# Loading edge features by the whole body instead of by the half, in the scatter stage of a four-layer graph kernel

## The chip, the cores and the metric

The kernel runs on one core of a Trainium2 chip. The metric is the time of one execution on the device in microseconds (us), lower being better. Runs of one kernel differ by some tenths of a per cent (below), so a time is given as the median of several runs.

## The reference

Four graph layers follow one another on 3125 nodes with 128 features and 103125 directed edges. Each layer normalises the nodes, applies a relu and adds the layer's result. The first layer is the one this change touches: it takes 64 features per edge through the lower part of `msg_w1`.

```python
src, dst = edge_index                       # 103125 edges
msg_input = concat([node_feats[dst], edge_feats], axis=1)      # 128 + 64 columns
h = leaky_relu(msg_input @ msg_w1 + msg_b1)
messages = h @ msg_w2 + msg_b2
aggregated = segment_sum(messages, src, num_segments=n)
h2 = leaky_relu(concat([node_feats, aggregated], axis=1) @ upd_w1 + upd_b1)
return h2 @ upd_w2 + upd_b2
# then: an attention layer, a GCN layer with mish, a mean layer with relu, over the same edges
```

## The kernel before

The kernel first sorts the edges: it counts them by pairs of node tiles (prologue), then writes one row of 132 floats for every edge (the 128 values of its features times the lower part of `msg_w1`, and four more) to its place in the table `sorted_rows` in device memory, and then reads this table tile by tile for the first layer; the other layers work on matrices of counts made on the way. The change lies in the writing of the rows, the scatter stage.

**Before the stage's rows can be written** the table has to hold zeros. SyncE issues 188 clearing DMAs (`sorted_rows<-zrow`, 528 KB each), 131 of them in the prologue and 57 at the start of the stage (L650). GpSimd waits for all of them (`s_zd`, L882).

**The stage's loops.** The edges lie as 128 partitions by 806 columns. One column is one row for each of 128 partitions. A half is CH = 13 columns, a body is K = 26 columns, and there are BODIES = 31 bodies. For one body the engines do this:

- SyncE loads the edge features (`ef`, from `in_edge_attr_dram`), in two body buffers that alternate. Each load is three DMAs: partitions 0 to 111 (L641), 112 to 126 (L642) and the last one, which is shorter at the end (L646). The loads of the first two bodies are issued by ScalarE at the start of the stage (L673 to L676). Before each load SyncE waits on `s_te`, the count of pairs of columns that TensorE has transposed.
- TensorE goes through 13 pairs of columns (`step`, L843): it transposes a pair (L849, `s_pet<-ident,ef`), and multiplies the transposed pair of before with the weights (`project`, L841). Before the pairs 0 and MEET = 6 it waits on the semaphore of the load (L846). Between the pairs it makes the transposed one-hots and the lookups for the next half (L810, L818, L831).
- ScalarE copies both products out of PSUM (`eT` at L708, `rows` at L692), and writes the four further values of a half's rows (L701 to L703). At L697 it waits until the rows of the body before, in the same half, have been scattered, because `rows` holds two halves.
- VectorE works out the position of each row (`begin`, `places`, `positions`).
- GpSimd issues one indirect DMA per column (L893, `sorted_rows<-rows,posi`), 806 in all, each writing 128 rows. It waits for positions, for the further values, and at the columns 0, 4 and 8 of a half for the projected pairs (L888 to L892).

The DMAs that read the table in the next stage are issued by ScalarE (L959); the change doesn't touch them.

Of the kernel before, what the change touches and what calls it, by code (L numbers as in the profile page):

```python
# [20 lines left out]
ds = bass.ds  # L21

P = 128
# [5 lines left out]
ED = 64  # L29
E = 103125  # L30
EC = -(-E // P)
# [47 lines left out]
def build(nc, x, src, dst, ea, et, w1, b1, w2, b2, u1, c1, u2, c2,  # L79
# [6 lines left out]
    with ExitStack() as top:  # L86
# [3 lines left out]
        def sem(name):  # L90
            return top.enter_context(nc.semaphore(name))
# [97 lines left out]
        with ExitStack() as srt:  # L189
# [378 lines left out]
            with ExitStack() as ctx:  # L568
                def sb2(name, shape, dt=F32):
                    return ctx.enter_context(nc.sbuf_tensor(name, shape, dt))  # L570
# [11 lines left out]
                ef = sb2("ef", [P, 2, 2, CH, ED])  # L582
# [22 lines left out]
                s_row = [[sem("s_row%d_%d" % (b, h)) for h in range(2)] for b in range(2)]  # L605
# [23 lines left out]
                efv = [ef[:, b, :, :, :].rearrange("p h c d -> p (h c d)") for b in range(2)]  # L629
                rowv = rows[:].rearrange("p h c w -> p (h c) w")  # L630

                def prev(i, q):
                    return (i, q - 1) if q else (i - 1, PAIRS - 1)
# [4 lines left out]
                def load(eng, i, b, h):  # L638
                    c0 = (i * 2 + h) * CH
                    eav = ea[0:(P - 1) * EC, :].rearrange("(p c) d -> p c d", c=EC)  # L640
                    eng.dma_start(ef[0:PW, b, h, :, :], eav[0:PW, ds(c0, CH), :]).then_inc(s_row[b][h], 16)  # L641
                    eng.dma_start(ef[PW:P - 1, b, h, :, :], eav[PW:P - 1, ds(c0, CH), :]).then_inc(s_row[b][h], 16)  # L642

                def load_last(eng, i, b, h, n):
                    c0 = (P - 1) * EC + (i * 2 + h) * CH
                    eng.dma_start(ef[P - 1:P, b, h, 0:n, :], ea[ds(c0, n), :].unsqueeze(0)).then_inc(s_row[b][h], 16)  # L646

                @block.sync
                def _(sp):
                    with sp.Fori(CLEARED, TT // ZR) as n:  # L650
                        sp.dma_start(zv[ds(n, 1)].squeeze(0), zrow[:].rearrange("p k w -> p (k w)")).then_inc(s_zd, 16)
                    whole = ER // CH // 2
                    even = whole // 2 * 2
                    with sp.Fori(1, even // 2) as m:
                        for b in range(2):
                            for h in range(2):
                                sp.wait_ge(s_te, (m * 2 + b - 2) * PAIRS + (MEET + 1, PAIRS)[h])
                                load(sp, m * 2 + b, b, h)
                                load_last(sp, m * 2 + b, b, h, CH)
                    for i in range(even, BODIES):  # L660
                        for h in range(2):
                            sp.wait_ge(s_te, (i - 2) * PAIRS + (MEET + 1, PAIRS)[h])
                            load(sp, i, i % 2, h)
                            n = min(CH, ER - (i * 2 + h) * CH)
                            if n > 0:
                                load_last(sp, i, i % 2, h, n)
                            else:
                                load_last(sp, 0, i % 2, h, 1)

                @block.scalar  # L670
                def _(act):
                    act.wait_ge(s_pad, 1)
                    for b in range(2):  # L673
                        for h in range(2):
                            load(act, b, b, h)
                            load_last(act, b, b, h, CH)  # L676
# [125 lines left out]
                def _(pe):  # L802
# [40 lines left out]
                    def step(i, m, b, first, final):  # L843
                        for q in range(PAIRS):
                            if q in (0, MEET):
                                pe.wait_ge(s_row[b][q // MEET], m * 48 + 48)  # L846
                                if not (first and q == 0):
                                    project(*prev(i, q), first)
# [1222 lines left out]
```

## Time and profile before

| what | us |
|---|---|
| runs of the kernel, three | 3619.15, 3620.48, 3625.71 |
| their median | 3620.48 |
| the profiled execution, its own time | 3622.26 |
| its span, from the first to the last instruction | 3620.5 |
| scatter stage: first row written from / last indirect DMA issued at | 280.36 / 1305.36 |

The span is on the profile's clock and begins at its first instruction; 1.8 us of the profiled execution lie around it. A time in a row of the timeline is the start in us from the beginning of the span, then the duration. A name such as `SPq` means the queue part of an engine, which issues DMAs; a DMA's row gives the time of issuing, not of moving the bytes. "[0.30 <-issue]" behind a row is the idle time of the engine ahead of it, and what ended it. The page cuts the span into 40 slices of 90.5 us: the scatter stage is in the slices 4 to 15.

### The profile page before, as it was taken

The numbers are of one execution on the slowest core, as the hardware profiler recorded it, in microseconds if no ns is written. First come the engines' busy times: TensorE is split into PE (matmuls) and PEld (weight loads), VectorE is DVE, ScalarE is ACT, GpSimd is POOL, SyncE is SP. The second block draws the span as 40 slices with busy tenths as digits, with TensorE's granted clock in tenths as the row PEclk, the third lists the DMA queues.
The fourth block names the chain that finished last, engine by engine and source line by source line (L and its number), as shares of the span: only waits on it lengthen the run. The fifth ranks groups of instructions, "written<-read, shape, count | busy, mean of one in ns | idle before, by whom it ended". The sixth has DMA issues, their size and how long they took to land. (4 is left out here: it accounts for less than half of the span.)

```text
span 3620.5 us, 86869 instructions
## 1 busy us (share of the span) xinstructions
PE 2662.3 (74%) x19674; PEld 1960.8 (54%) x19675; DVE 2576.7 (71%) x7923; ACT 1605.6 (44%) x4084; POOL 1999.0 (55%) x2354
## 2 busy tenths in 40 slices
PE   2323555555554549999999999999989777779399
PEld 1212333334343438888888888888852322334245
DVE  8744666666666649999999999999967499820601
ACT  2011222222222238888877888878846133210201
POOL 1006777777777778888888888888810000000100
PEclk9976676767677769999999999999989799979697
DMA  9992222222222248888888888888848388656182
GB/s 383 415 406 69 77 81 77 81 77 82 77 78 80 67 118 228 228 228 227 226 228 226 227 225 229 228 227 227 224 157 304 149 291 293 231 220 234 63 333 76
DMA packets 699414, 696.68 MB, mean 192 GB/s; under 512 B 48174, under 2 KB 630528, under 8 KB 689632
## 3 DMA queue, kind: packets, MB, share of 16 engines
q1 hardware_dynamic: 478018, 536.77, 44.1%
q10 hardware_dynamic: 195550, 104.71, 11.9%
q0 software_dynamic: 25792, 54.52, 4.5%
q8 instruction: 28, 0.46, 0.1%
q14 instruction: 26, 0.21, 0.0%
HBM read 340.91 MB, written 354.90 MB: 192 GB/s over the span
## 5 line engine op out<-in xcount | busy, mean ns | idle before, releaser
L893 POOL DMA_INDIRECT sorted_rows<-rows,posi x806 | 780.6, 969 | 338.8 <-issue 313.5
L1175 DVE SCALAR_TENSOR_TENSOR acc<-acc,keep,pm 128x256 f32<-128x256 f32 x1504 | 717.7, 477 | 28.7 <-issue 13.4
L841 PE MATMUL s_peq<-sb_w1bb,eT 128*128 128x256 f32 x806 | 353.0, 532 | 439.5 <-ACT eT L708 420.6
L1002 POOL TENSOR_SCALAR ohs_e<-iota,rt 128x128 f32<-128x128 f32 x1128 | 663.0, 603 | 12.4 <-DMA rt<-sorted_rows 12.4
L1102 PE MATMUL pm<-ohw_e,ohs_e 128*128 128x128 f32 x3008 | 662.7, 302 | 0.0
L1011 POOL TENSOR_TENSOR hid<-pre_e,excess 128x512 f32<-128x512 f32 x376 | 518.1, 1378 | 142.1 <-ACT excess L1038 142.1
L1108 PE MATMUL px<-PN,dT 128*128 x4512 | 498.4, 219 | 0.1
L1054 ACT ACTIVATE ohw_e<-ohd_e,rt 128x128 f32<-128x128 bf16 x1504 | 474.6, 386 | 0.0
L1102 PEld LDWEIGHTS pm<-ohw_e,ohs_e 128*128 128x128 f32 x3008 | 459.4, 193 | 0.0
L841 PEld LDWEIGHTS s_peq<-sb_w1bb,eT 128*128 128x128 f32 x806 | 173.4, 266 | 479.3 <-ACT eT L708 471.0
L1119 PE MATMUL ps<-hid,ohs_e 128*128 128x129 f32 x3008 | 417.9, 281 | 0.9 <-POOL hid L1011 0.9
L1987 POOL TENSOR_TENSOR Z<-Z,Q 128x640 f32<-128x640 f32 x5 | 9.1, 1825 | 719.7 <-DVE Q L1965 719.7
L1108 PEld LDWEIGHTS px<-PN,dT 128*128 128x128 bf16 x4512 | 382.4, 99 | 18.3 <-issue 0.3
L1101 PE MATMUL pm<-ohd_e,ohs_e 128*128 128x128 bf16 x1504 | 334.0, 222 | 54.3 <-DVE acc L1175 23.1
L1119 PEld LDWEIGHTS ps<-hid,ohs_e 128*128 128x128 f32 x3008 | 365.5, 191 | 1.2 <-POOL hid L1011 1.1
L1038 ACT ACTIVATE excess<-pre_e 128x512 f32<-128x512 f32 x376 | 237.2, 631 | 261.4 <-DVE pre_e L1163 261.4
L766 DVE SCALAR_TENSOR_TENSOR junkR<-s_binrows,binc,later 128x128 f32<-128x128 f32 x806 | 235.9, 347 | 87.1 <-PE s_binrows L818 87.1
L1859 PE MATMUL num<-ab,hw 128*128 128x512 f32 (+1 forms) x700 | 273.4, 554 | 19.2 <-DMA ab<-count_matrices 19.2
L1163 DVE TENSOR_TENSOR pre_e<-px,rt 128x512 f32<-128x512 f32 x376 | 258.7, 688 | 14.8 <-PE px L1108 3.5
L701 ACT ACTIVATE rows<-lo 128x26 f32 (+1 forms) x62 | 15.4, 249 | 569.8 <-DMA sorted_rows<-rows,posi 569.8
L1155 DVE TENSOR_TENSOR ohd_e<-iota,rt 128x512 bf16<-128x512 bf16 x376 | 257.0, 684 | 0.2 <-DVEq L1147 0.2
L1045 ACT ACTIVATE dT<-pdt 128x512 bf16<-128x512 bf16 x376 | 216.0, 574 | 40.2 <-PE pdt L1079 40.2
(299 smaller groups left out, 4364.4 us busy)
## 6 DMA issues: line engine op xcount, KB each, us to landing
count_matrices<-acc SPq DMA_DIRECT2D x1504, 128.0 KB, 2.5
ab<-count_matrices SPq DMA_DIRECT2D x75, 1600.0 KB, 8.4
sorted_rows<-zrow SPq DMA_DIRECT2D x188, 528.0 KB, 10.2
rt<-sorted_rows ACTq DMA_DIRECT2D x184, 528.0 KB, 4.5
arb<-count_matrices SPq DMA_DIRECT2D x25, 1664.0 KB, 6.8
arb<-count_matrices SPq DMA_DIRECT2D x25, 1536.0 KB, 6.5
ef<-in_edge_attr_dram SPq DMA_DIRECT2D x58, 364.0 KB
sorted_rows<-rows,posi POOLq DMA_INDIRECT x806
```

What stands on the lines that cost most here:

```text
L841: nc.tensor.matmul(pe_q[:, q % 2, 0:2 * D], eT[:, q % 2, :], w1bb[:], start=True, stop=True).then_inc(s_q, 1)
L893: pool.indirect_dma_start(sortd, bass.IndirectOffsetOnAxis(ap=posi[:, h, c:c + 1], axis=0), rows[:, h, c, :], None).then_inc(s_sc[h], 16)
L1002: last = nc.gpsimd.tensor_scalar(ohs[:, k % BUFS, j, :], iota128[:], rt[:, k, j, D + 1:D + 2], None, ALU.is_equal)
L1011: nc.gpsimd.tensor_tensor(hid[:, k % 2, :, 0:D], pre[:, k % 2, :, :], excess[:, k % 2, :, :], ALU.add).then_inc(s_g, 1)
L1054: last = nc.scalar.activation(ohw[:, k % BUFS, j, :], ohd[:, k % BUFS, j, :], ACT.Copy, scale=rt[:, k, j, D + 2:D + 3])
L1101: nc.tensor.matmul(pm[:, q, j % 2, 0:P], ohs16[:, kp % BUFS, j, :], ohd[:, kp % BUFS, j, :], start=True, stop=True)
L1102: last = nc.tensor.matmul(pm[:, q, j % 2, P:2 * P], ohs[:, kp % BUFS, j, :], ohw[:, kp % BUFS, j, :], start=True, stop=True)
L1108: last = nc.tensor.matmul(px[:, kh % 2, j, :], dT[:, kh % 2, j, :], PN[:, ds(dt[j], 1), part, :].squeeze(1), start=(part == 0), stop=(part ...
L1119: last = nc.tensor.matmul(ps[:, k % 2, 0:D + 1], ohs[:, k % BUFS, j, :], hid[:, k % 2, j, :], start=(j == 0), stop=(j == G - 1))
L1163: nc.vector.tensor_tensor(pre[:, k % 2, :, :], px[:, k % 2, :, :], rt[:, k, :, 0:D], ALU.add).then_inc(s_pre, 1)
L1175: nc.vector.scalar_tensor_tensor(acc[:, k % SUMS, j, :], before, keep[:, at:at + 1] if isinstance(at, int) else keep[:, ds(at, 1)], pm[:, ...
L1859: last = nc.tensor.matmul(num[:, c, 0:b - a], hw[:, r, :], ab[:, r, :, :].rearrange("p q d -> p (q d)")[:, a:b], start=first and r == 0, s ...
```

## The change

The buffer `ef` has the same bytes, without the axis of halves. One load brings the 26 columns of a body and adds to one semaphore for each buffer, in place of two loads of 13 columns with a semaphore for each half. SyncE issues the load of body i after all pairs of body i-2 have been transposed; before, the first half of body i was issued after the first 7 pairs of body i-2, and the second half after all 13. TensorE waits for the load at pair 0 alone.

```diff
--- before.py
+++ after.py
@@ -579,7 +579,7 @@
                 BODIES = NCH // 2
                 PW = P - 16
                 PARTS = ((0,), (1,), (2, 3))
-                ef = sb2("ef", [P, 2, 2, CH, ED])
+                ef = sb2("ef", [P, 2, K, ED])
                 eT = sb2("eT", [2 * ED, 2, P])
                 rows = sb2("rows", [P, 2, CH, ROW])
                 binc = sb2("binc", [P, 2, CH])
@@ -602,7 +602,7 @@
                 br = pb2("s_binrows", [P, 2, 4, P])
                 tq = pb2("s_turned", [P, 2 * 4, P], F16)
                 lk = pb2("s_looked", [P, BANK])
-                s_row = [[sem("s_row%d_%d" % (b, h)) for h in range(2)] for b in range(2)]
+                s_row = [sem("s_row%d" % b) for b in range(2)]
                 s_tl = sem("s_tables_in")
                 s_idx = sem("s_row_indices")
                 s_hv = sem("s_half_onehots")
@@ -626,7 +626,7 @@
                 s_dgo = sem("s_dve_passed")
                 block = ctx.enter_context(nc.Block())
 
-                efv = [ef[:, b, :, :, :].rearrange("p h c d -> p (h c d)") for b in range(2)]
+                efv = [ef[:, b, :, :].rearrange("p c d -> p (c d)") for b in range(2)]
                 rowv = rows[:].rearrange("p h c w -> p (h c) w")
 
                 def prev(i, q):
@@ -635,45 +635,39 @@
                 def after(i, h):
                     return (i, 1) if h == 0 else (i + 1, 0)
 
-                def load(eng, i, b, h):
-                    c0 = (i * 2 + h) * CH
+                def load(eng, i, b):
                     eav = ea[0:(P - 1) * EC, :].rearrange("(p c) d -> p c d", c=EC)
-                    eng.dma_start(ef[0:PW, b, h, :, :], eav[0:PW, ds(c0, CH), :]).then_inc(s_row[b][h], 16)
-                    eng.dma_start(ef[PW:P - 1, b, h, :, :], eav[PW:P - 1, ds(c0, CH), :]).then_inc(s_row[b][h], 16)
-
-                def load_last(eng, i, b, h, n):
-                    c0 = (P - 1) * EC + (i * 2 + h) * CH
-                    eng.dma_start(ef[P - 1:P, b, h, 0:n, :], ea[ds(c0, n), :].unsqueeze(0)).then_inc(s_row[b][h], 16)
+                    eng.dma_start(ef[0:PW, b, :, :], eav[0:PW, ds(i * K, K), :]).then_inc(s_row[b], 16)
+                    eng.dma_start(ef[PW:P - 1, b, :, :], eav[PW:P - 1, ds(i * K, K), :]).then_inc(s_row[b], 16)
+
+                def load_last(eng, i, b, n):
+                    eng.dma_start(ef[P - 1:P, b, 0:n, :], ea[ds((P - 1) * EC + i * K, n), :].unsqueeze(0)).then_inc(s_row[b], 16)
 
                 @block.sync
                 def _(sp):
                     with sp.Fori(CLEARED, TT // ZR) as n:
                         sp.dma_start(zv[ds(n, 1)].squeeze(0), zrow[:].rearrange("p k w -> p (k w)")).then_inc(s_zd, 16)
-                    whole = ER // CH // 2
-                    even = whole // 2 * 2
+                    even = ER // K // 2 * 2
                     with sp.Fori(1, even // 2) as m:
                         for b in range(2):
-                            for h in range(2):
-                                sp.wait_ge(s_te, (m * 2 + b - 2) * PAIRS + (MEET + 1, PAIRS)[h])
-                                load(sp, m * 2 + b, b, h)
-                                load_last(sp, m * 2 + b, b, h, CH)
+                            sp.wait_ge(s_te, (m * 2 + b - 1) * PAIRS)
+                            load(sp, m * 2 + b, b)
+                            load_last(sp, m * 2 + b, b, K)
                     for i in range(even, BODIES):
-                        for h in range(2):
-                            sp.wait_ge(s_te, (i - 2) * PAIRS + (MEET + 1, PAIRS)[h])
-                            load(sp, i, i % 2, h)
-                            n = min(CH, ER - (i * 2 + h) * CH)
-                            if n > 0:
-                                load_last(sp, i, i % 2, h, n)
-                            else:
-                                load_last(sp, 0, i % 2, h, 1)
+                        sp.wait_ge(s_te, (i - 1) * PAIRS)
+                        load(sp, i, i % 2)
+                        n = min(K, ER - i * K)
+                        if n > 0:
+                            load_last(sp, i, i % 2, n)
+                        else:
+                            load_last(sp, 0, i % 2, 1)
 
                 @block.scalar
                 def _(act):
                     act.wait_ge(s_pad, 1)
                     for b in range(2):
-                        for h in range(2):
-                            load(act, b, b, h)
-                            load_last(act, b, b, h, CH)
+                        load(act, b, b)
+                        load_last(act, b, b, K)
                     act.dma_start(keep[:], tilef[0:TT].partition_broadcast(P)).then_inc(s_tl, 16)
                     for k in range(3):
                         act.dma_start(tilei[:, k, :], tiler[k:k + 1, 0:TT]).then_inc(s_tl, 16)
@@ -842,10 +836,10 @@
 
                     def step(i, m, b, first, final):
                         for q in range(PAIRS):
-                            if q in (0, MEET):
-                                pe.wait_ge(s_row[b][q // MEET], m * 48 + 48)
-                                if not (first and q == 0):
-                                    project(*prev(i, q), first)
+                            if q == 0:
+                                pe.wait_ge(s_row[b], m * 48 + 48)
+                            if q in (0, MEET) and not (first and q == 0):
+                                project(*prev(i, q), first)
                             nc.tensor.matmul(pe_t[:, q % 2, 0:P], efv[b][:, 2 * q * ED:2 * (q + 1) * ED], ident[:], is_transpose=True,
                                              start=True, stop=True).then_inc(s_te, 1)
                             if q not in (0, MEET):
```

In SyncE's program the loop over pairs of bodies (the rows from the loop's opening on; `ef` is the body buffer, and ISA and REGISTER_ALU are the steps that compute addresses and carry waits) read before:

```order
L641 ISA [waits s_features_turned]
L641 DMA ef<-in_edge_attr_dram 112x832
L642 ISA
L642 DMA ef<-in_edge_attr_dram 15x832
L646 ISA
L646 DMA ef<-in_edge_attr_dram 1x832
L657 REGISTER_ALU
L641 ISA [waits s_features_turned]
L641 DMA ef<-in_edge_attr_dram 112x832
```

and reads now:

```order
L640 ISA [waits s_features_turned]
L640 DMA ef<-in_edge_attr_dram 112x1664
L641 ISA
L641 DMA ef<-in_edge_attr_dram 15x1664
L644 ISA
L644 DMA ef<-in_edge_attr_dram 1x1664
L653 REGISTER_ALU
L640 ISA [waits s_features_turned]
L640 DMA ef<-in_edge_attr_dram 112x1664
```

The second wait of the earlier piece was for the second half of the same body; it is now the one for the next body, and each DMA is twice as wide.

In ScalarE's program the start of the stage (the loads of the bodies 0 and 1, the tables `keep` and `tilei`, and then the first copies) read before:

```order
L641 DMA ef<-in_edge_attr_dram 112x832
L642 DMA ef<-in_edge_attr_dram 15x832
L646 DMA ef<-in_edge_attr_dram 1x832
L677 DMA keep<-tile_keeps 128x1504
L679 DMA tilei<-tile_rows 1x1504 x3
L687 ACTIVATE ohT<-s_turned 128x384 [waits s_onehots_turned,s_rows_padded]
```

where the first three rows are the last of four such groups, and reads now:

```order
L640 DMA ef<-in_edge_attr_dram 112x1664 [waits s_rows_padded]
L641 DMA ef<-in_edge_attr_dram 15x1664
L644 DMA ef<-in_edge_attr_dram 1x1664
L640 DMA ef<-in_edge_attr_dram 112x1664
L641 DMA ef<-in_edge_attr_dram 15x1664
L644 DMA ef<-in_edge_attr_dram 1x1664
L671 DMA keep<-tile_keeps 128x1504
L673 DMA tilei<-tile_rows 1x1504 x3
```

Six DMA issues have gone from the head of this queue; all behind them stands as before.

In TensorE's program (inside `step`, at the middle of a body; `s_peq` is the projection, `s_pet` the transposition) the wait at pair MEET read before:

```order
L841 MATMUL s_peq<-sb_w1bb,eT 128x256 [waits s_projected_copied,s_features_copied,s_row1_1]
L849 MATMUL s_pet<-ident,ef 128x128 x2
L841 MATMUL s_peq<-sb_w1bb,eT 128x256 [waits s_projected_copied,s_features_copied]
L810 MATMUL s_turned<-identh,ohF 128x128 [waits s_onehots_copied,s_half_onehots]
L810 MATMUL s_turned<-identh,ohF 128x128 x2
```

and reads now:

```order
L835 MATMUL s_peq<-sb_w1bb,eT 128x256 [waits s_projected_copied,s_features_copied]
L843 MATMUL s_pet<-ident,ef 128x128 x2
L835 MATMUL s_peq<-sb_w1bb,eT 128x256 [waits s_projected_copied,s_features_copied]
L804 MATMUL s_turned<-identh,ohF 128x128 [waits s_onehots_copied,s_half_onehots]
L804 MATMUL s_turned<-identh,ohF 128x128 x2
```

The load's semaphore has gone from the middle of the body; no instruction of TensorE has changed its place.

## Rows read from the trace of the kernel before

**Rows 1.** The page: the span, and sections 1 and 2 for GpSimd and the DMAs.

```profile
span 3620.5 us, 86869 instructions
...
POOL 1006777777777778888888888888810000000100
...
DMA  9992222222222248888888888888848388656182
```

**Rows 2.** Groups by line on GpSimd, 280 to 1310 us: count, busy us, mean ns, idle.

```profile
L893 POOL DMA_INDIRECT sorted_rows<-rows,posi x806 | 780.6, 969 | 338.8 <-issue 313.5 <-ACT rows L692 25.3
```

**Rows 3.** Waits, 200 to 1350 us: total us, times, longest us.

```profile
ACT rows L701 <- DMA sorted_rows<-rows,posi: 569.8, 60, 80.2
...
POOL sorted_rows L893 <- issue: 313.5, 723, 93.4
...
POOL sorted_rows L893 <- ACT rows L692: 25.3, 83, 0.3
```

**Rows 4.** Timeline of GpSimd: its first and its last indirect DMA.

```profile
280.36 1.20 POOL L893 DMA_INDIRECT sorted_rows<-rows,posi  x1 [93.43 <-issue]
...
1305.36 0.96 POOL L893 DMA_INDIRECT sorted_rows<-rows,posi  x1 [0.30 <-issue]
```

**Rows 5.** Waits of SyncE's queue, 270 to 1310 us.

```profile
SPq L641 <- PE s_pet L849: 863.8, 56, 36.6
```

**Rows 6.** Windows of the stage's start; the last three columns: TensorE's clock, DMA share, GB/s.

```profile
180.00:262.00 82.00, 24.46 (x127) 16.57 (x127) 36.99 (x230) 10.02 (x37) 5.82 (x2) 0.74 1.02 414
262.00:280.30 18.30, 0.00 (x0) 0.00 (x0) 0.00 (x0) 0.00 (x0) 0.00 (x0) 0.50 0.50 187
```

**Rows 7.** Timeline of SyncE: the two loads of body 13, and the next (start us, us).

```profile
637.50 0.32 SPq L641 DMA_DIRECT2D ef<-in_edge_attr_dram  x1
...
653.73 0.32 SPq L641 DMA_DIRECT2D ef<-in_edge_attr_dram  x1
...
654.76 0.23 SPq L646 DMA_DIRECT2D ef<-in_edge_attr_dram  x1
669.34 0.32 SPq L641 DMA_DIRECT2D ef<-in_edge_attr_dram  x1
```

**Rows 8.** Timeline of ScalarE: its first and its last issue of a feature load.

```profile
184.01 0.36 ACTq L641 DMA_DIRECT2D ef<-in_edge_attr_dram  x1
...
188.50 0.28 ACTq L646 DMA_DIRECT2D ef<-in_edge_attr_dram  x1
```

**Rows 9.** Timeline of TensorE: the first transposition, and the first product after its long wait.

```profile
193.03 0.69 PE L849 MATMUL s_pet<-ident,ef 128*128 128x128 f32 x2
...
298.86 1.22 PE L841 MATMUL s_peq<-sb_w1bb,eT 128*128 128x256 f32 x2 [78.32 <-ACT eT L708]
```

**Rows 10.** Timeline of TensorE: transpositions that begin body 13, and its second half.

```profile
686.35 0.38 PE L849 MATMUL s_pet<-ident,ef 128*128 128x128 f32 x2
...
702.42 0.38 PE L849 MATMUL s_pet<-ident,ef 128*128 128x128 f32 x2
```

**Rows 11.** Windows of 1 us behind the load at 653.73, columns as in Rows 6.

```profile
654.00:655.00 1.00, 0.90 (x4) 0.56 (x4) 0.89 (x6) 0.56 (x2) 0.69 (x2) 1.00 0.55 43
655.00:656.00 1.00, 0.48 (x2) 0.30 (x2) 1.00 (x3) 0.38 (x2) 0.79 (x1) 1.00 0.53 180
656.00:657.00 1.00, 0.19 (x1) 0.00 (x0) 0.92 (x5) 0.00 (x0) 0.91 (x1) 1.00 0.92 330
657.00:658.00 1.00, 0.94 (x9) 0.58 (x9) 1.00 (x9) 0.00 (x0) 0.70 (x2) 1.00 0.23 76
```

**Rows 12.** The tile sorted_rows: durations of one in ns, minimum/median/maximum, first and last start.

```profile
L893 POOL DMA_INDIRECT sorted_rows<-rows,posi x806: 954/959/1314, 280.4 to 1305.4; - x162
```

**Rows 13.** Timeline of GpSimd behind the load issued at 669.34 us.

```profile
670.03 0.95 POOL L893 DMA_INDIRECT sorted_rows<-rows,posi  x1 [0.30 <-issue]
671.29 1.04 POOL L893 DMA_INDIRECT sorted_rows<-rows,posi  x1 [0.30 <-issue]
672.63 1.02 POOL L893 DMA_INDIRECT sorted_rows<-rows,posi  x1 [0.30 <-issue]
```

## The prediction

> **What bounds the kernel now.** Start with the page's slices [rows 1]. In the slices 4 to 15 GpSimd is at 6 to 8 tenths in every one, while the DMA engines, full in the first three slices, fall to 2 tenths. An engine at 7 tenths need not be the bound, so the next view is its groups by line: 806 indirect DMAs, 780.6 us busy, 969 ns each, and 338.8 us idle ahead of them [rows 2]. The waits tell what that idle time is [rows 3]. One piece is 93.4 us long, the wait ahead of the first indirect DMA, which starts at 280.36 us [rows 4]. The other 722 pieces put down to "issue" have (313.5 - 93.4) / 722 = 0.30 us each; the 83 put down to ScalarE's copies have 25.3 / 83 = 0.30 us too, and none is longer than 0.3 us [rows 3]. So between its first and its last indirect DMA GpSimd waits for nobody: every gap is the 0.30 us that it needs between two issues anyway. From 280.36 to the end of the last at 1305.36 + 0.96 [rows 4] that is 1025.96 us, or 1.273 us for one column, 16.5 us for a half of 13 and 33.1 us for a body of 26.
>
> Two conditions hold up this pace. The work ahead of GpSimd must be ready, and the stage can't begin before the table is cleared. For the first, ScalarE waits 569.8 us for scatters to finish before it may refill `rows` [rows 3]; without the first, of 80.2 us, that is 489.6 / 59 = 8.3 us in each half of 16.5. TensorE and ScalarE therefore run ahead of GpSimd and are held back by its buffers. SyncE's queue is the most idle of all: it waits 863.8 us for TensorE's transpositions, with 56 loads to issue [rows 5]. For the second, the DMA engines are full from 180 to 262 us, at 414 GB/s and a share of 1.02, and the clearing drains behind that until the first indirect DMA [rows 6].
>
> **The change, part by part.**
>
> *Fewer DMAs issued.* SyncE issues 29 loads of three DMAs in place of 58, ScalarE 2 in place of 4. On SyncE one load takes from 653.73 to 654.76 + 0.23 us, 1.26 us of queue time [rows 7]; 29 of them less are 36.5 us of a queue that waits 863.8 us [rows 5]. Nothing stands behind these waits but the next load. Worth 0. On ScalarE the 12 issues last from 184.01 to 188.50 + 0.28 us [rows 8]; half of that, about 2.4 us, moves its first copies earlier. But TensorE, which those copies feed, runs into the full `rows` buffers well before the scatter, and waits 78.32 us for them until 298.86 us [rows 9]. Worth 0 while that wait stands; without it, at most the 2.4 us.
>
> The Trainium skill speaks about this part, "DMA: Bandwidth & Descriptors", section "Rules for kernel authors": gather many small transfers into a large one. By the fit of the same page (section "Anatomy of one DMA", 2.0 us fixed per DMA, given for DMAs of GpSimd) 93 DMAs less would be, as an estimate, 186 us; the trace gives 0, since these DMAs are waited for by nobody.
>
> *A later start of the first half.* Body 13 shows it. Its halves are now issued at 637.50 and 653.73 us [rows 7]. The second is the one that waits for all 13 pairs of body 11, and this is the new rule for the whole body. So the whole of body 13 would be issued at 653.73, and TensorE wants it at 686.35 us, where body 13 begins, instead of half of it at 702.42 [rows 10]. The lead falls from 48.7 us (702.42 - 653.73, and 48.9 for the first half) to 32.6 us. How long does a load take? Behind the issue at 653.73 the DMA engines rise to 0.53 and 0.92 of their time and are down at 0.23 by 658 us [rows 11]: a half is in within 4.3 us. A whole body has twice the bytes; if all of the 4.3 us doubles it is 8.6 us. Then 24.0 us of lead are left, and behind it 8.3 us more in each half before GpSimd notices [rows 3]. Worth 0. That margin is the cover, and what it costs without it is in the rivals.
>
> The same page's section says: issue a DMA early, and wait for it late. This speaks against the change, which gives away 16 us of lead for nothing on the path. The trace says that the lead was too long to matter: the price by the rule is 0 as well until a load takes over 32.6 us.
>
> *The wait at the beginning.* The first transposition is at 193.03 us [rows 9], 9.0 us behind the first issue [rows 8]. It now needs a whole body, not a half, at a time when the DMA engines are full [rows 6]. If it is late by the time that a half moves, 4.3 us [rows 11], or even by 10, TensorE still has the 78.32 us [rows 9] to take it from. Worth 0. The bytes that delay the clearing are the same: 2 bodies of 128 x 1664 x 4 bytes, 1.7 MB, 4.1 us at 414 GB/s [rows 6], before and after. The start of the stage at 280.36 us should not move by more than some tenths.
>
> *GpSimd's own issues beside a load.* This is the one place where the change can touch the bound. An indirect DMA takes 959 ns in the median, but up to 1314 [rows 12], and long ones stand behind loads: after the issue at 669.34 us [rows 7] the next ones take 0.95, 1.04 and 1.02 us [rows 13], just where the bytes move in the other load [rows 11]. In all the excess is 780.6 - 806 x 0.959 = 7.7 us [rows 2, 12], over some 56 half loads 0.14 us each. The change makes 28 loads of them, each with twice the bytes. If the excess goes with the number of loads, it falls to half, -3.8 us; if it goes with the time in which bytes move, it stays, 0. The ends beyond these are -7.7 us (it vanishes) and a growth that I take up below. The rows don't separate the two, so I take the middle, -2 us.
>
> *Sum.* 0 + 0 + 0 - 2 us. The profiled execution of before took 3622.26 us (span 3620.5), and would take about 3620. It lies 1.8 us above the median of the runs, 3620.48, so the forecast for a median is **3618.5 us**. The bound of what a measurement can tell from no change is about 0.2%, 7.2 us: this is no change that can be told.
>
> **Rivals.**
>
> *The stretch grows (slower).* A load twice as long can meet more indirect DMAs: within 8.6 us there are about 7. If each were stretched by the most that is seen, 1314 - 959 = 355 ns [rows 12], the stage would grow by 28 x 7 x 0.355 - 7.7 = 62 us, to 3682. Against it: the sample has 0.08 and 0.06 us for the two behind a load, and nothing for the one ahead [rows 13]. With every hit as large as those, 0.07 us, it is 28 x 7 x 0.07 - 7.7 = +6 us, 3627. It decides from a stretch of (7.2 + 7.7) / 28 = 0.53 us per load, four times the present one. Chance 0.07.
>
> *The whole-body wait comes to the front (slower).* If a load took longer than 32.6 us plus the 8.3 us of slack, TensorE would stand at pair 0 of every body, and each us beyond would cost 29 us. That wants five times the 8.6 us; nothing in the rows is near it. 3 us too late in each body would be 3706. Chance 0.01.
>
> *The stretch vanishes (faster).* If it comes from the placing of a load within the half, 7.7 us go: 3612.8. For it speaks only that the excess of one load is uneven. Its first part of -7.2 us is within no change, and it needs nearly all. Chance 0.07.
>
> *DMA issues were on the path after all (faster).* The 36.5 us of SyncE's queue, 3584. It contradicts SyncE's waits [rows 5]. Chance 0.01. (By the fit of the page named above, 186 us for 93 DMAs, this rival would end at an estimated 3434.)
>
> **How the numbers follow.** The main case (within -3.8 and 0 us of before) has 0.84, the rivals the rest: faster 0.08, same 0.84, slower 0.08. The main case's own range is 3616.7 to 3620.5, about which the runs of before spread from -1.3 to +5.2 us. Taking in the vanished stretch (3612.8, rounded down) and the stretched one at 0.07 us per hit (3627) gives 3612 to 3627, with no more than 0.1 outside.
>
> **What would show it.** Right: the 806 indirect DMAs start at 280 to 281 us and have again no gap above 0.3 us; their busy time lies between 773 and 782 us; SyncE has 29 loads and waits for transpositions as before, about 33 us apart; TensorE's first transposition may come some us later or earlier. Each of these answers one step. Wrong: GpSimd waiting for ScalarE's copies by more than 0.3 us (the lead was spent), a busy time of over 790 us (the stretch grew), or a first indirect DMA that moved by several us (the clearing met the loads otherwise than I think).

## The result, and the profile after

The changed kernel takes 3628.39 us (median of 32 runs, 3621.95 to 3635.73) against 3621.44 us for the kernel before (32 runs, 3614.87 to 3628.38): a ratio of 1.0020 with an interval of 1.0014 to 1.0025. It is slower by 7 us. The profiled execution took 3632.97 us, with a span of 3631.2.

Take first what the prediction spoke of, the scatter stage. The page answers to [rows 1], GpSimd's group by line to [rows 2], the tile of the table to [rows 12].

```profile
span 3631.2 us, 86594 instructions
...
POOL 1006777777777778888888888888810000000100
...
DMA  9992222222222248888888888888748488656182
```

```profile
L887 POOL DMA_INDIRECT sorted_rows<-rows,posi x806 | 778.9, 966 | 339.2 <-issue 315.1 <-ACT rows L686 24.1
```

```profile
L887 POOL DMA_INDIRECT sorted_rows<-rows,posi x806: 954/958/1362, 280.5 to 1303.9; - x162
...
L953 ACTq DMA_DIRECT2D rt<-sorted_rows x184: 378/444/482, 1327.8 to 2613.8; - x184
```

The stage begins where it began and ends 1.5 us earlier in this profile: the last indirect DMA is issued at 1303.9 us, not at 1305.36 [rows 4]. The waits say why it is no longer. They are those of [rows 3], and the row of SyncE's queue that of [rows 5]:

```profile
ACT rows L695 <- DMA sorted_rows<-rows,posi: 570.1, 60, 82.5
...
POOL sorted_rows L887 <- issue: 315.1, 727, 93.7
...
POOL sorted_rows L887 <- ACT rows L686: 24.1, 79, 0.3
```

```profile
SPq L640 <- PE s_pet L843: 903.2, 28, 52.9
```

GpSimd has the same gaps as before, (315.1 - 93.7) / 726 = 0.30 us, and SyncE waits even longer for fewer loads. The timeline of SyncE has one load of a body every 33.1 us in the mean (two of them below), and the windows behind the first of these show it moving, as in [rows 7] and [rows 11]:

```profile
652.30 0.32 SPq L640 DMA_DIRECT2D ef<-in_edge_attr_dram  x1
...
685.88 0.32 SPq L640 DMA_DIRECT2D ef<-in_edge_attr_dram  x1
```

```profile
654.00:655.00 1.00, 0.67 (x2) 0.30 (x2) 0.97 (x5) 0.00 (x0) 0.69 (x2) 1.00 0.81 326
655.00:656.00 1.00, 0.40 (x4) 0.26 (x4) 0.95 (x5) 0.00 (x0) 0.69 (x2) 1.00 1.01 330
656.00:657.00 1.00, 0.54 (x6) 0.32 (x5) 1.00 (x11) 0.00 (x0) 0.76 (x1) 0.93 0.86 282
657.00:658.00 1.00, 0.00 (x0) 0.00 (x0) 1.00 (x9) 0.00 (x0) 0.94 (x1) 0.50 0.27 85
```

In the last two columns, the share and the rate of the DMA engines, the whole body is in by 658 us, 5.7 us behind its issue, and 28 us before TensorE begins that body at 686.60 us.

So the loss lies elsewhere. The row of ScalarE in the tile of the table, above, finds it: these are the row loads of the next stage, which reads `sorted_rows` and forms the first layer's sums. From its first to its last row load it takes 2613.8 - 1327.8 = 1286.0 us. In the kernel before the same row read:

```profile
L959 ACTq DMA_DIRECT2D rt<-sorted_rows x184: 375/441/478, 1329.8 to 2609.8; - x184
```

That is 1280.0 us. No line of the diff is in this stage. Its loop has 47 iterations of eight steps; 183 row loads at four in an iteration are 45.75 iterations, of 27.98 us before and 28.11 us after. The 6.0 us are 0.13 us in every iteration. SyncE's records of the same loop have it too: from one of its branches to the next are 27.94 us in the median before and 28.08 after. What lies behind the last row load is another 6.7 us longer in this execution (1017.4 against 1010.7 us of the span), but that part took from 1003.5 to 1017.4 us in the profiles of this study with no regard to the edits, so nothing is read from it.

VectorE is taken as the engine that sets the pace: after the change it is busy for 1198 of the 1240 us between 1350 and 2590, more than any other (TensorE has 1183; the run `a_place` below bears it out). Next the waits there: VectorE's idle time ahead of its accumulations (`acc`, 1350 to 2590 us), first before and then after:

```profile
DVE acc L1175 <- issue: 13.1, 69, 0.3
```

```profile
DVE acc L1169 <- issue: 20.6, 87, 0.4
```

The 7.5 us more are of the size of the loss. "Issue" means that no engine was waited for. The timeline of VectorE in one iteration has the place; before:

```profile
1640.24 0.69 DVE L1163 TENSOR_TENSOR pre_e<-px,rt 128x512 f32<-128x512 f32 x1
1641.10 0.48 DVE L1175 SCALAR_TENSOR_TENSOR acc<-acc,keep,pm 128x256 f32<-128x256 f32 x1 [0.17 <-issue]
```

and after, with the same two instructions of the following step behind them:

```profile
1640.55 0.69 DVE L1157 TENSOR_TENSOR pre_e<-px,rt 128x512 f32<-128x512 f32 x1
1641.54 0.48 DVE L1169 SCALAR_TENSOR_TENSOR acc<-acc,keep,pm 128x256 f32<-128x256 f32 x1 [0.29 <-issue]
...
1644.28 0.69 DVE L1157 TENSOR_TENSOR pre_e<-px,rt 128x512 f32<-128x512 f32 x1
1645.00 0.48 DVE L1169 SCALAR_TENSOR_TENSOR acc<-acc,keep,pm 128x256 f32<-128x256 f32 x1
```

From the start of the addition to the start of the accumulation are 0.86 us before and 0.99 us after, but 0.72 us in the following step. Between the two stands, in the program, no work of VectorE but `st = place(...)`: it loads one register from a table on the chip, the node tile to which a sum is added. The row of that load (duration of one in ns, minimum/median/maximum), before and after:

```profile
L62 DVEq TENSOR_LOAD <-tilei x355: 303/308/552, 1350.5 to 2587.5; - x178
```

```profile
L62 DVEq TENSOR_LOAD <-tilei x353: 303/308/669, 1352.6 to 2588.3; - x177
```

By their place in the iteration (medians of the records between 1380 and 2550 us, here and below), seven of eight loads take 306 to 308 ns in either kernel. The eighth, always the one between the two instructions shown first, has a median of 430 ns before and 563 ns after: again 0.13 us. In VectorE's records the accumulation starts 303 to 305 ns behind the end of this load in seven of the eight steps, the slow one among them, and some 360 ns in the one with the loop's branch. So a longer load delays it by as much. SyncE and TensorE load registers from the same table at about this time, and ScalarE issues its row load.

What differs there is SyncE. It has the same loop, with four DMAs in a step that write the sums out. The timeline of SyncE, each DMA looked up by itself, for the four behind the loop's branch, just ahead of that slow load, before and after:

```profile
1637.28 0.38 SPq L981 DMA_DIRECT2D count_matrices<-acc  x1
1637.91 0.37 SPq L981 DMA_DIRECT2D count_matrices<-acc  x1
1638.53 0.37 SPq L981 DMA_DIRECT2D count_matrices<-acc  x1
1639.15 0.37 SPq L981 DMA_DIRECT2D count_matrices<-acc  x1
```

```profile
1637.59 0.38 SPq L975 DMA_DIRECT2D count_matrices<-acc  x1
1638.26 0.37 SPq L975 DMA_DIRECT2D count_matrices<-acc  x1
1639.00 0.37 SPq L975 DMA_DIRECT2D count_matrices<-acc  x1
1639.62 0.37 SPq L975 DMA_DIRECT2D count_matrices<-acc  x1
```

The intervals are 0.63, 0.62 and 0.62 us before, and 0.67, 0.74 and 0.62 us after: SyncE loses 0.16 us while it catches up behind the branch, and its own register load for the next step comes later by that much. In the records of SyncE's single instructions the second interval has a gap of 132 to 135 ns, where the same gap of the kernel before has 44 to 46 ns; the rest of the 0.16 us lies in the gaps beside it. Such a gap, some 0.09 us too long and called a **cut** below, is in both kernels and in every iteration. Before, it stands behind the 109th of the loop's 146 instructions, where SyncE has caught up and waits for VectorE anyway. After, there are two, behind the 10th and behind the 138th. The change took 29 instructions out of SyncE's part of the scatter stage, ahead of this loop, and 138 is 109 + 29: counted from the start of SyncE's program the place is the same, and the other cut is 128 instructions earlier.

The theory to test: **A**, the loss comes from the 29 instructions by which SyncE's program is shorter, through SyncE's lateness behind the branch and the register loads. The rivals, with the letters of the expectations below: **B**, ScalarE's program, shorter by six DMAs; **C**, the numbers of the semaphores, which moved by two; **D**, the loads themselves (data moved by whole bodies, at other times); **E**, that each length of SyncE's program has its own time, whatever the place of the cut; **F**, that what happens at the cut gets in the way of VectorE's reads, whatever it does to SyncE's time.

### The profile page after: what moved, and what is told of

Same layout as the page of the kernel before. It is cut to its first block and busy times, and to the rows that moved or that the text cites. A ratio compares the mean times of both kernels' runs of the same rounds, so it can differ in the third digit from the quotient of the medians.

```text
span 3631.2 us, 86594 instructions
## 1 busy us (share of the span) xinstructions
PE 2667.0 (73%) x19674; PEld 1961.8 (54%) x19675; DVE 2577.3 (71%) x7923; ACT 1605.3 (44%) x4084; POOL 2000.8 (55%) x2354
## 5 line engine op out<-in xcount | busy, mean ns | idle before, releaser
L887 POOL DMA_INDIRECT sorted_rows<-rows,posi x806 | 778.9, 966 | 339.2 <-issue 315.1
L1169 DVE SCALAR_TENSOR_TENSOR acc<-acc,keep,pm 128x256 f32<-128x256 f32 x1504 | 717.7, 477 | 34.3 <-issue 20.9
```

The lines of the kernel that those rows point to most:

```text
L887: pool.indirect_dma_start(sortd, bass.IndirectOffsetOnAxis(ap=posi[:, h, c:c + 1], axis=0), rows[:, h, c, :], None).then_inc(s_sc[h], 16)
L1169: nc.vector.scalar_tensor_tensor(acc[:, k % SUMS, j, :], before, keep[:, at:at + 1] if isinstance(at, int) else keep[:, ds(at, 1)], pm[:, ...
```

## The experiments

Ratios are to the kernel before, in runs on the same chip. Added instructions raise a semaphore that nobody waits for, so they change the length of a program and little else: those at the end of SyncE's part run from 1215 us on, some 0.06 us each, well ahead of the next stage. In `b_late3` they stand inside the loop, to take time there.

**The 29 instructions given back** (`a_sp29`), at the end of SyncE's part of the scatter stage:

```diff
+                    for _ in range(29):
+                        sp.sem_inc(s_dgo, 1)
```

> The changed kernel with 29 semaphore increments that nobody waits for at the end of SyncE's part of the scatter stage, so that SyncE's next loop begins as many instructions into its program as before the change. Theory A (the loss lies in the stage that reads the sorted rows: SyncE's program became 29 instructions shorter, its loop there is placed otherwise, and VectorE's register loads, which share a moment with SyncE's, take longer): 3619 us, 0.998 of the changed kernel and 0.9995 of the kernel before; VectorE's idle time by issue ahead of its accumulation back from 20.6 to about 13 us. Theory B (ScalarE's program, 6 instructions shorter), C (semaphores numbered otherwise) and D (the whole-body loads themselves): 3628 us, 1.002 of the kernel before, idle time still about 21 us.

Measured: 3622.42 us, ratio 0.9996 (0.9987 to 1.0005). The loss is gone, with the loads of whole bodies still in place. The next stage is back at 2608.7 - 1327.7 = 1281.0 us, the cut at the 109th instruction, and VectorE's idle time almost where it was (the row of the waits, then that of the tile):

```profile
DVE acc L1171 <- issue: 14.3, 75, 0.4
```

```profile
L955 ACTq DMA_DIRECT2D rt<-sorted_rows x184: 374/444/479, 1327.7 to 2608.7; - x184
```

B, C and D fall as the cause: this kernel has all three as the changed kernel has them.

**The loss without the change** (`b_sp99`): the kernel before with 99 such instructions, which is 128 less the 29, and so puts the cut where it is after.

```diff
+                    for _ in range(99):
+                        sp.sem_inc(s_dgo, 1)
```

> The kernel before with 99 such increments at the same place: 128 less the 29, which by theory A puts SyncE's next loop where the change put it, if its program is cut into blocks of 128 instructions. The loads stay halves. A: 3628 us, 1.002 of the kernel before; idle time of VectorE by issue about 21 us, its longest register load about 670 ns. B, C and D: 3621.5 us, no change, about 13 us and 550 ns.

Measured: 3629.28 us, ratio 1.0015 (1.0006 to 1.0024), a longer program by which the kernel before loses 6.6 us. The stage (1286.3 us) and the idle time in the waits are those of after:

```profile
DVE acc L1177 <- issue: 21.4, 84, 0.4
```

**ScalarE's program made as long as before** (`a_act6`), with six additions at the end of its part:

```diff
+                    for _ in range(6):
+                        act.sem_inc(s_ago, 1)
```

> The changed kernel with 6 such increments at the end of ScalarE's part of the scatter stage, which gives its program the length of before; SyncE's stays short. B: 3620 us. A, C and D: 3628 us, idle time of VectorE by issue about 21 us.

Measured: 3628.40 us, 1.0017 (1.0008 to 1.0026), idle time 21.1 us. No effect; B is out by itself too.

**The semaphores' numbers put back** (`a_sem2`):

```diff
                 s_row = [sem("s_row%d" % b) for b in range(2)]
+                spare = [sem("spare%d" % k) for k in range(2)]
```

> The changed kernel with two semaphores that nobody uses, allocated behind the two of the loads, so that all later semaphores have the numbers of before. C: 3620 us. A, B and D: 3628 us, idle time of VectorE by issue about 21 us.

Measured: 3628.29 us, 1.0014 (1.0005 to 1.0023), idle time 21.2 us. No effect; C is out by itself too.

**The cut at other places of the loop** (`a_sp88`, `a_sp118`): as the first experiment, with 88 and with 118 additions, which put it at the 50th and the 20th instruction.

> The changed kernel with 88 inert increments at the end of SyncE's part of the scatter stage. If the program is cut into blocks of 128 instructions, the cut in SyncE's next loop (146 instructions) then lies at its 50th, in the third step of eight, where SyncE waits for VectorE anyway. Theory A (a cut costs SyncE some 0.09 us, and this costs the kernel only where SyncE is late already, just behind the loop's branch): as before the change, 3620 us, period of the loop 27.94 us. Rival E (each program length has its own time, whatever the place of the cut): no forecast, anywhere from 3615 to 3630.

> The same with 118 increments: one cut, at the loop's 20th instruction, in its second step, where SyncE still catches up after the branch. Theory A: slower, as the changed kernel, 3628 us, or in between (3624 to 3630), period 28.0 to 28.1 us.

Measured: 3621.30 us, 1.0006 (0.9997 to 1.0015), and 3623.68 us, 1.0006 (0.9997 to 1.0015). The intervals hold both no loss and most of the loss, so by the times these runs are inconclusive. VectorE's idle time, 15.1 and 17.0 us, says no more: it lies between that of the first two experiments, but `a_late12` below, with its cut at the 109th, has 17.2.

SyncE's own records answer better. They have the long gap (137 and 138 ns) at the 50th and at the 20th instruction, where A puts it, and they have the period of the loop that A forecast. In the median iteration it is 27.94 us in the kernel before and 27.95 in `a_sp29` (cut at the 109th), 27.96 in `a_sp88` (50th), 28.01 in `a_sp118` (20th), and 28.08 and 28.09 in the kernel after and in `b_sp99` (10th). So a cut at the 50th costs next to nothing, and one at the 20th costs part of the loss; E gives no reason for such an order. Each is one profile, and two further kernels with the cut at the 109th have 27.97 (`a_halfbytes`) and 27.98 (`a_late12`), so the 28.01 of `a_sp118` is only just clear of the spread. How the loss falls off between the 10th and the 50th stays open.

**SyncE made late without moving the cut** (`b_late3`): the kernel before, with three additions behind the first DMA of the loop's first step. The cut stays at the 109th instruction.

```diff
+                        if k == 0 and j == 0:
+                            for _ in range(3):
+                                sp.sem_inc(s_go, 1)
```

> The kernel before with three inert increments in SyncE's loop, behind the first DMA of the first of eight steps, some 0.12 us of SyncE's time; the cut stays in the sixth step. Theory A (SyncE's lateness is what counts, not the cut itself): slower by 5 to 7 us, 3628 us, period about 28.08 us, VectorE's idle time by issue about 21 us. Rival F (what is fetched at the cut gets in the way of VectorE's reads): 3622 us, no change.

Measured: 3628.81 us, 1.0031 (1.0021 to 1.0041), the stage 2617.7 - 1328.2 = 1289.5 us. The waits of VectorE, the row of its register load, and SyncE's first two DMAs behind the branch, each looked up by itself:

```profile
DVE acc L1178 <- issue: 24.1, 94, 0.5
```

```profile
L62 DVEq TENSOR_LOAD <-tilei x352: 303/308/773, 1351.8 to 2588.5; - x176
```

```profile
1637.67 0.38 SPq L981 DMA_DIRECT2D count_matrices<-acc  x1
1638.49 0.37 SPq L981 DMA_DIRECT2D count_matrices<-acc  x1
```

SyncE's second DMA comes 0.82 us behind the first, in place of 0.63, and the eighth of VectorE's register loads has a median of 624 ns. F, which forecast no change, is out as the cause: SyncE's lateness makes the loss with the cut left in the sixth step. The direction is as A forecast. The size is not: 1.0031 is some 11 us and not 5 to 7, with a delay of 0.19 us and not 0.12.

**The register load taken off VectorE's path** (`a_place`): the changed kernel, with the load moved behind one accumulation and one making of one-hots, from just before the third accumulation of the step to just before the fourth.

```diff
-                    if three:
-                        st = place(*back(i, k, 3))
                     if two:
                         collect(*back(i, k, 2), first, 2)
                     if not (final and k >= RING - 2):
                         onehots(*back(i, k, -2), first and k + 2 < RING)
+                    if three:
+                        st = place(*back(i, k, 3))
```

> The changed kernel with VectorE's register load moved 1.3 us later in each step, from under the addition to under the making of the one-hots (0.68 us as well); SyncE's program as the change left it. Theory A says that the load is long because it meets the loads of SyncE and TensorE and the row load at one moment: then it is short again at its new place, VectorE's idle time by issue falls from 21 to under 5 us, 3608 to 3614 us. If the load is long wherever it stands in this step, 3628 us.

Measured: 3573.82 us, 0.9875 (0.9859 to 0.9890). The sign is as expected, and the size is far beyond it. VectorE has no "issue" ahead of an accumulation left in the waits, only TensorE's products, and the stage takes 2564.6 - 1328.2 = 1236.4 us. The waits, the timeline of one step, and its register load, looked up by itself:

```profile
DVE acc L1169 <- PE pm L1096: 14.9, 45, 0.7
```

```profile
1638.94 0.69 DVE L1157 TENSOR_TENSOR pre_e<-px,rt 128x512 f32<-128x512 f32 x1
1639.55 0.47 DVE L1169 SCALAR_TENSOR_TENSOR acc<-acc,keep,pm 128x256 f32<-128x256 f32 x1
1639.94 0.68 DVE L1149 TENSOR_TENSOR ohd_e<-iota,rt 128x512 bf16<-128x512 bf16 x1
1640.54 0.48 DVE L1169 SCALAR_TENSOR_TENSOR acc<-acc,keep,pm 128x256 f32<-128x256 f32 x1
```

```profile
L62 DVEq TENSOR_LOAD <-tilei x1: 544/544/544, 1639.6 to 1639.6; - x1
```

From addition to accumulation it is now 0.61 us, in a step that had 0.72. I had taken the load as hidden in the seven steps where the waits show no idle time ahead of it. It cost some 0.1 us in each of them: (1286.0 - 1236.4) / 45.75 / 8 = 0.136 us a step, the slow one included.

The reason given in the expectation did not come true. At its new place the load is not short: in two of eight steps its median is 554 and 577 ns, and the one shown takes 544. But it delays nothing there, for from the one-hots to the accumulation behind it are 0.60 us, as in the changed kernel without a load between them. What changed is when VectorE's queue gets to it. At the old place the load begins 0.11 us behind the start of the addition (median), too late to be done before the accumulation could start. At the new one it begins 0.49 us ahead of the start of the one-hots, some 0.4 us later in the step than before and not 1.3.

**The same move in the kernel before** (`b_place`), with the same lines moved:

> The kernel before, loads by halves, with VectorE's register load under the one-hots as in the run a_place. If the gain of a_place is that of the load's place alone: 3574 us, 0.9875 of the kernel before, and the whole-body loads are worth nothing that can be told (within 0.2% of a_place). If the whole-body loads have a part in it: over 3580 us.

Measured: 3576.59 us, 0.9878 (0.9861 to 0.9894), the stage 2564.4 - 1327.9 = 1236.5 us. The gain is that of the load's place alone, and with the load there the change costs nothing that these runs can tell.

**Both** (`a_place_sp29`): the moved load and the 29 instructions.

> a_place with the 29 inert increments of a_sp29. Theory A with the register load out of VectorE's way: SyncE's lateness has nothing to lengthen, so 3572 to 3575 us, as a_place. If SyncE's lateness reaches VectorE by another way as well (the writes of the sums): 3566 to 3570 us.

Measured: 3572.40 us, 0.9868 (0.9851 to 0.9884), the stage 1236.4 us. As without the 29. Once the register load is out of the way SyncE's lateness is worth nothing, which is the last link of A: SyncE's loop has 26.99 us in the median iteration in all three. These three are the fastest kernels of the study, and not to be told from each other.

**The lead of a load nearly used up** (`a_late12`): as `a_sp29`, with every load issued 12 pairs of columns later, so that TensorE waits for it.

```diff
-                            sp.wait_ge(s_te, (m * 2 + b - 1) * PAIRS)
+                            sp.wait_ge(s_te, (m * 2 + b - 1) * PAIRS + 12)
...
-                        sp.wait_ge(s_te, (i - 1) * PAIRS)
+                        sp.wait_ge(s_te, (i - 1) * PAIRS + 12)
```

> a_sp29 with each load of a body issued 12 transposed pairs later, about 1 us ahead of the moment at which TensorE wants it. The prediction's cover: 8.3 us of slack in each half take up a load of 5 to 9 us, so the scatter stage ends as before, at 1303 to 1306 us, with TensorE's waits visible and GpSimd's none or few; 3622 us. If the slack isn't there: 29 waits of 4 to 8 us reach GpSimd, 3740 to 3850 us.

Measured: 3620.15 us, 1.0001 (0.9992 to 1.0011). The waits of TensorE, the timelines of SyncE and of TensorE around one load, and the waits of GpSimd:

```profile
PE s_peq L837 <- DMA ef<-in_edge_attr_dram: 106.9, 29, 5.1
```

```profile
716.62 0.32 SPq L640 DMA_DIRECT2D ef<-in_edge_attr_dram  x1
```

```profile
722.38 1.22 PE L837 MATMUL s_peq<-sb_w1bb,eT 128*128 128x256 f32 x2 [2.99 <-DMA ef<-in_edge_attr_dram]
723.39 0.64 PE L845 MATMUL s_pet<-ident,ef 128*128 128x128 f32 x2
```

```profile
POOL sorted_rows L889 <- issue: 313.1, 721, 93.6
...
POOL sorted_rows L889 <- ACT rows L688: 25.9, 85, 0.3
```

TensorE now stands still for 106.9 / 29 = 3.7 us in each body, and GpSimd's gaps are what they were. In the body shown TensorE wants the load at 722.38 - 2.99 = 719.39 us, 2.8 us behind its issue, and goes on 5.8 us behind the issue.

**Half the bytes** (`a_halfbytes`): as `a_sp29`, each load bringing only the first 13 of its 26 columns, so the rows of the other half are made from features that were never loaded. It asks what the lengthening of GpSimd's DMAs goes with.

```diff
-                    eng.dma_start(ef[0:PW, b, :, :], eav[0:PW, ds(i * K, K), :]).then_inc(s_row[b], 16)
+                    eng.dma_start(ef[0:PW, b, 0:CH, :], eav[0:PW, ds(i * K, CH), :]).then_inc(s_row[b], 16)
```

> a_sp29 with only the first 13 of the 26 columns of features loaded (the other half of the features is left out, so the output isn't the reference's): as many loads as the changed kernel, half the bytes in each. GpSimd's busy time over its 806 indirect DMAs is 778.7 us in a_sp29, 6.6 us above 806 times the median. If the stretch goes with the bytes: 775.4 us. If it goes with the number of loads: 778.7 us.

Measured, one run: 3619.08 us; GpSimd's 806 DMAs are busy for 777.9 us. That is within what the nine profiles with loads of whole bodies differ by among themselves (777.1 to 779.2 us), and the 775.4 expected by the bytes is below all of them. In this one run the lengthening doesn't go with the bytes. It doesn't follow that it goes with the number of loads (see "Mis-sized" below).

## Why the prediction was wrong

The forecast was 3618.5 us, between 3612 and 3627, and 3628.39 us was measured.

**The step that failed** is *Fewer DMAs issued*, in the sentence "Nothing stands behind these waits but the next load", and its "Worth 0". Inside the stage that was so. But SyncE's program goes on behind these waits, and the loop that writes the sums in the next stage stood 29 instructions earlier in it. This moved SyncE's cut to right behind the branch of that loop, made it late there, lengthened one register load of VectorE in eight by 0.13 us, and cost 6.0 us over the loop. The sum had no term outside the scatter stage. Giving the 29 back took the loss away (0.9996), and moving the cut in the kernel before made it (1.0015).

**The rivals** on record don't describe it: GpSimd's stretch did not grow, no wait came to the front, and DMA issues were not on the path. That the stretched case, at 3627 us, comes near the measured time is chance.

**The steps inside the stage held.** The first indirect DMA is at 280.49 us (forecast 280 to 281), no gap is above 0.3 us, the busy time is 778.9 us (forecast 773 to 782), SyncE waits 28 times for transpositions, and its loads are 33.1 us apart (forecast about 33). The whole body is in 5.7 us behind its issue (forecast at most 8.6), and the lead is 686.60 - 652.30 = 34.3 us (forecast 32.6). *A later start of the first half* was worth 0 with its cover measured: with the load issued 2.8 us ahead of the moment at which TensorE wants it, TensorE waits and the time still doesn't move. *The wait at the beginning* was 0, with TensorE waiting 80.69 us for the full buffers behind it, as before 78.32 us [rows 9]. And the 93 DMAs less are, by themselves, worth the 0 that the waits gave: with SyncE's 29 instructions given back the ratio is 0.9996. The estimate of 186 us by the fit in the Trainium skill, "DMA: Bandwidth & Descriptors", section "Anatomy of one DMA", is not borne out here.

**Mis-sized**: the -2 us of *GpSimd's own issues beside a load*. Profiled against profiled it was 778.9 - 780.6 = -1.7 us, as forecast. But the four profiles with loads of a half have 777.7 to 780.6 us, and the nine with whole bodies 777.1 to 779.2; the means differ by 0.4 us, with an uncertainty of about 0.5. Halving the number of loads did not take off the 3.8 us that the prediction gave for a lengthening by their number, and halving the bytes (`a_halfbytes`) did not take off 3.3. The -2 us was the middle between that and 0; the profiles lie near 0, and that the first pair has -1.7 is chance. The 56 and 28 loads of its working are those that wait; there are 58 and 29, which changes the term by nothing that counts.

**What stays open.** Why one register load in eight is long is not shown. That the register loads of VectorE and TensorE wait for one of SyncE, and for ScalarE's issue, at the same table, is argued from their times alone, and `a_place`, where two in eight are long, doesn't settle it. Nor is it shown what SyncE loses at the cut. The Trainium skill, "Runtime: NRT & Kernel Launch", section "Instruction fetch mechanics", says that engines fetch their programs in blocks of 256 instructions, and that crossing from one to the next is mostly hidden. What these traces show is a loss of 0.09 us at places 128 instructions apart, in every iteration; whether it is such a fetch no run here tells.

## What to carry to other kernels

A change that takes instructions out of one stage moves every later instruction of that engine's program; when the in-stage sum is below a few tenths of a per cent, look at the tight loops that follow on the same engine, and pad the program to tell the two apart. A register load in the queue of the engine that sets the pace is not free because the waits show no idle time behind it: its place in the step was worth some 44 us here, against 7 for the change. Look at when the queue gets to it, and put it where the queue is well ahead of the engine. Time the stages apart (first and last row of one tile do it) before looking for a cause where the diff is.

## What was not expected of the hardware

- SyncE's instructions lose about 0.09 us in one gap (130 to 140 ns in place of 39 to 46), at fixed places of its program, 128 instructions apart, in every iteration of a loop of 146 instructions. Shifting the program by 29 instructions that do nothing moved the time by 6 to 7 us of 3621.
- A register load of VectorE takes 306 to 308 ns in the median in seven steps of eight, and in the eighth 430 ns in the kernel before, 563 in the kernel after and 624 in `b_late3`. What makes it long is open.
- Where such a load begins 0.11 us behind the start of an instruction of 0.69 us, the next instruction starts 0.72 us behind that start and not 0.61, without an idle time in the waits. Where it begins 0.49 us ahead of an instruction of 0.68 us, the next one starts 0.60 us behind that start, with the load or without it.
